# VectorE in a graph layer's message stage: one-hots four tiles ahead instead of eight, transposed sums added two steps later

### Which function is being tuned?

```python
m_in = jnp.concatenate([h[src], h[dst], edge_attr], axis=1)
m = relu(m_in @ eW1 + eb1) @ eW2 + eb2
agg = jax.ops.segment_sum(m, dst, num_segments=h.shape[0])
h_upd = relu(concat([h, agg], axis=1) @ nW1 + nb1) @ nW2 + nb2
x = layernorm(x + layer_norm(h + h_upd, ln_gamma, ln_beta))
```

### What does the change do?

VectorE begins with one call of `hots` instead of two, and at every fourth step makes the one-hots of the tiles four ahead, not eight. The four adds of an octet come at the steps 5 to 8 after its last tile, not 3 to 6. ScalarE's and TensorE's loops get two more empty steps at the end. Everything else stays in place.

```diff
         for j in range(4):
-            add_at.setdefault(last + 3 + j, []).append(4 * o + j)
+            add_at.setdefault(last + 5 + j, []).append(4 * o + j)
...
                         hots(0)
-                        hots(4)
                         for s in range(n_tiles):
                             join(s)
-                            if s % 4 == 0 and s + 8 < n_tiles:
-                                hots(s + 8)
+                            if s % 4 == 0 and s + 4 < n_tiles:
+                                hots(s + 4)
...
-                        for s in range(n_tiles + 8):
+                        for s in range(n_tiles + 10):
                             if s < n_tiles:
                                 for b in start_at.get(s + LEAD, []):
                                     square(b)
...
-                        for s in range(n_tiles + 8):
+                        for s in range(n_tiles + 10):
                             if s + PB - 1 < n_tiles:
                                 prod(s + PB - 1)
```

### Where does the old version spend its time?

One profiled execution on the slowest core, in us unless ns is written; L12 is line 12 of the kernel. 1 busy time (PEld: TensorE's weight loads), 2 busy tenths in 40 slices (PEclk: granted clock), 3 DMA queues, 4 the chain that ended last, 5 costly groups with the idle time before them and its releaser, 6 DMA issues. The chain is left out here.

```text
span 1361.5 us, 21414 instructions
## 1 busy us (share of the span) xinstructions
PE 1137.4 (84%) x4757; PEld 516.4 (38%) x4757; DVE 777.7 (57%) x2205; ACT 671.0 (49%) x1668; POOL 767.5 (56%) x649
## 2 busy tenths in 40 slices
PE   5477768776899438979999999999998899699996
PEld 4344333332666313433222222222333333255654
DVE  8398989898434066205555555555565566133354
ACT  2346544544323125346777777667887787110011
POOL 0178888888888501414777777767766563212222
PEclk9768988889999769989999999999999899799998
DMA  9678877778878487676888888888999785100000
GB/s 338 249 119 128 140 118 122 117 111 122 125 115 118 55 272 245 230 263 184 252 252 253 254 255 271 262 261 261 287 277 259 225 266 160 27 24 24 26 16 33
DMA packets 134057, 242.15 MB, mean 178 GB/s; under 512 B 23492, under 2 KB 72005, under 8 KB 133148
## 3 DMA queue, kind: packets, MB, share of 16 engines
q0 software_dynamic: 62512, 136.01, 43.0%
q1 hardware_dynamic: 70444, 94.28, 23.2%
q10 hardware_dynamic: 960, 10.35, 1.9%
HBM read 184.00 MB, written 56.56 MB: 177 GB/s over the span
## 5 line engine op out<-in xcount | busy, mean ns | idle before, releaser
L1424 PE MATMUL ps_p_ma<-rhs_ma,lhs_ma 97*128 97x512 f32 x784 | 404.5, 626 | 31.2 <-DVE gatA L1275 15.2
L1202 POOL DMA_INDIRECT gatA<-A_scratch,sci x324 | 309.9, 957 | 180.0 <-PE ps_s_ma L1435 83.1
L830 POOL DMA_INDIRECT table_scratch<-msg_q,idx_q x204 | 331.0, 1623 | 87.1 <-issue 60.6
L1361 ACT ACTIVATE gatA<-gatA 128x512 f32<-128x512 f32 x324 | 200.4, 618 | 114.7 <-DVE gatA L1275 114.6
L1275 DVE TENSOR_TENSOR gatA<-ps_p_ma,gatA 128x512 f32<-128x512 f32 x324 | 214.3, 679 | 57.1 <-PE ps_p_ma L1424 56.7
L1424 PEld LDWEIGHTS ps_p_ma<-rhs_ma,lhs_ma 97*128 97x128 f32 x784 | 122.2, 190 | 270.0 <-issue 182.6
L750 PE MATMUL ps_k_d<-kr_d,lw_d 128*128 128x250 f32 (+3 forms) x376 | 148.4, 515 | 65.9 <-DVE M L608 33.9
L1293 DVE TENSOR_TENSOR M<-ps_s_ma,M 128x128 f32 x264 | 74.9, 284 | 133.1 <-PE ps_s_ma L1441 130.2
L1351 ACT ACTIVATE lhs_ma<-drow_ma,nwin 32x128 f32<-32x128 int32 (+1 forms) x264 | 116.1, 440 | 13.3 <-DMA drow_ma<-in_dst_row 13.3
L750 PEld LDWEIGHTS ps_k_d<-kr_d,lw_d 128*128 128x128 f32 x376 | 71.0, 218 | 116.8 <-ACT lw_d L672 57.5
L686 ACT COPY msg_q<-ps_m_q 128x1024 f32<-128x1024 f32 x51 | 51.6, 1012 | 120.8 <-DMA table_scratch<-msg_q,idx_q 72.1
(11 more groups left out here) (154 smaller groups left out, 1457.3 us busy)
## 6 DMA issues: line engine op xcount, KB each, us to landing
rhs_ma<-B_scratch SPq DMA_DIRECT2D x264, 64.0 KB, 3.3
srow_q<-in_src_row SPq DMA_DIRECT2D x51, 256.0 KB
lhs_ma<-in_eaT SPq DMA_DIRECT2D x98, 128.0 KB
table_scratch<-M ACTq DMA_DIRECT2D x3, 3328.0 KB, 17.3
win_q<-xk_scratch SPq DMA_DIRECT2D x204, 32.0 KB
A_scratch<-wts SPq DMA_DIRECT2D x25, 256.0 KB, 2.0
B_scratch<-wts SPq DMA_DIRECT2D x25, 256.0 KB, 3.5
drow_ma<-in_dst_row SPq DMA_DIRECT2D x98, 64.0 KB
```

What stands on the lines that cost most here:

```text
L830: pool.indirect_dma_start(table[table_of[i]][:, :], bass.IndirectOffsetOnAxis(ap=idx[:, i % (4 * IQ):i % (4 * IQ) + 1], axis=0), msg[:, s, ...
L1202: pool.indirect_dma_start(gat(t), None, A_d[:, :], bass.IndirectOffsetOnAxis(ap=sci[:, t:t + 1], axis=0)).then_inc(m_gat[t % NGAT], 16)
L1361: act.activation(gat(t), gat(t), ACT.Relu).then_inc(m_relu, 1)
L1424: pe.matmul(ps_p[:, t % PB, :], lhs[0:SW + EA + 1, t % (4 * NQ), :], rhs[0:SW + EA + 1, b % 8, :], start=True, stop=True).then_inc(m_prod, 1)
```

### What were the times without the change?

| | |
|---|---|
| time | 1362.1 us (1361.83 to 1362.78) |
| profiled execution | 1363.36 us, span 1361.5 us |
| TensorE busy | 1137.4 us (84%) |
| VectorE busy | 777.7 us (57%) |
| ScalarE busy | 671.0 us (49%) |
| GpSimd busy | 767.5 us (56%) |

### Did it help?

Faster: a run takes 2.7% less time than it did.

The changed kernel takes 1326.8 us (median of 6 runs, 1321.0 to 1331.5) against 1362.0 us before: a ratio of 0.9733, with a 95% interval of 0.9708 to 0.9757. The profiled execution took 1328.24 us with a span of 1326.4 us.

The account below looks back on a forecast made before the run. The prediction took TensorE to set the message stage's pace, with only its idle gaps to win: 1362.1 us, minus 18 us behind VectorE's joins, plus 4 us for later loads, gives 1348 us, range 1342 to 1359 us.

Parts of the forecast that it names:

- what makes TensorE wait, and that the change ends it: Message stage: VectorE waits 2.22 us for transposes before its next join, idling TensorE 0.39 us; nearly all such idle time closes.
- only its remaining gaps can be won: Message stage: TensorE is busy 77.4 and 75.3 of 80 us; VectorE's joins own 18.0 us of its idle time.
- the one-hots as a part without a price of its own: Octets of eight tiles: one-hots made eight tiles ahead wait for just-issued sums; four ahead ask for older sums; no separate size.
- two more buffers are enough: Adds two joins later: TensorE finds two more free buffers, two products of about 1 us each, against a 0.39 us gap.
- I give back about 4 us: Message stage loads: DMA share is already 0.97 in one window; a faster TensorE shortens every load's lead, costing about 4 us.
- The way to 1370 us: lhs_ma loads: eight further waits like the 3.2 us cost 26 us against 18 won; slower by over 0.2%: chance 0.07.

### Why was the prediction wrong in size and right in direction?

**Right: what makes TensorE wait, and that the change ends it.** The prediction said that VectorE came too early to its adds (and, eight tiles ahead, to its one-hots), stood waiting for TensorE's own later work, and so freed the next product buffers too late. The trace after has 0.2 us of TensorE's idle time before products in the octets of eight tiles and none of it behind the joins. That VectorE waits was not what cost the time, but where: with the one-hots alone moved it idled 120.1 us before the adds, with the adds alone moved 109.8 us before the one-hots, and each half brought its gain all the same. With both moved its waits for sums and transposes also became shorter (80.3 us between 600 and 920 us, against 132.5 us before). In their place came 24.9 us of waits for gathered rows, of which there had been none; the octets show no loss by them, most of them still take 9.70 us.

**Wrong: "only its remaining gaps can be won", 18.0 us.** This is the step that failed. It took the idle time that the profile writes before TensorE's products for the price of the late joins. The main cause of the measured gain is a larger loss, hidden in TensorE's busy time: an octet of eight tiles took 10.85 us from start to start and takes 9.70 us, so 1.15 us were lost in each, of which 0.29 us were shown as idle. The 31 intervals between the 32 octets give 31 x 1.15 = 35.7 us; measured between the first and the last transposes, 338.6 - 303.3 = 35.3 us.

Why busy time hides it can be counted in one place. A product is two matmuls. Ten product matmuls that wait for nothing took 4.39 us from start to start, 0.44 us each, while a single one is shown with a length of 0.59 us. In a stream the last 0.15 us or so of what the profile draws lie under the next matmul; when the next is late, they lie open and count as busy. The late product behind the transposes started 1.32 us after the one before it, instead of about 0.87 us: 0.45 us lost, of which 0.29 us were shown as idle. The Trainium skill warns of this measure in "Perfetto Trace Analysis", section "Identifying the Most-Contended Engine": the busy share of matmuls does not tell well how close a kernel is to its limit, because matmuls are pipelined. The traces agree: 39.0 of 40 us busy before with 136 matmuls, 40.0 us after with 151. The Trainium skill adds in "Perfetto Trace Analysis", section "Tensor Engine Instruction (MATMUL, LD_WEIGHTS)", that the profiler estimates the end of a matmul and does not observe it; no run here could test that.

**Wrong: the one-hots as a part without a price of its own.** No idle time of TensorE stood behind them, so the sum held nothing for them. With the one-hots moved alone the kernel took 1343.8 us, about 19 us less than before. They had delayed a product and, through ScalarE's copy of the sums, the transposes: the two products ahead of the transposes took 2.29 us with the early one-hots and 1.82 us without. With the adds moved alone the kernel took 1336.8 us; they gave the rest of the octet, 0.64 of 1.16 us.

**Right: two more buffers are enough.** The prediction said that with the adds two steps later TensorE finds two more free buffers, which cover VectorE's wait. Even one more was enough. With the adds one step later instead of two, the kernel took 1326.6 us, and the octet 9.70 us, the same as the full change.

**Right in kind, wrong in size: "I give back about 4 us" to late loads.** The prediction said that a faster TensorE shortens the lead of every load. The octets of four tiles fell from 5.69 to 5.07 us wherever no load was late; over 34 of them that is 34 x 0.62 = 21 us. All of it was given back: the stretch took 200.1 us before and 202.0 us after. The waits for lhs_ma rose to 13.6 us, and ScalarE waited 31.1 us for the row loads, which made the transposes wait 9.6 us. Behind the longer waits TensorE also ran more slowly: its granted clock was 0.92 and 0.91 in the two windows from 960 to 1040 us, while the kernel before had 1.00 in these octets but for one window of 0.91. A part of the late loads is the order of issue: with the features' loads put ahead of the rhs_ma loads and the row loads on ScalarE's queue, the same bytes took the kernel from 1326.8 to 1315.0 us. How much of the rest belongs to full DMA engines (share 1.04 between 920 and 960 us) is open; fewer bytes were not tried.

The sum as it came out, from the two profiled executions: 1.6 us up to the first octet, 35.3 us in the octets of eight, -1.9 us in the octets of four, 0.1 us behind them: 35.1 us. The range was too narrow because both of its ends were built on the shown idle time. The way to 1370 us, late loads that cost more than the change wins, did not come: late loads cost what the octets of four could have won, and little beyond it. Its price was misread besides: it counted the 3.2 us of waits for lhs_ma as one wait, while they were four, the longest of 2.2 us.

### What carries over to other kernels?

Price a wait of TensorE by the spacing of its starts, late against undisturbed, not by the idle time before it; here TensorE was shown 97% busy, and the octet still became 10.6% shorter. When an engine that frees buffers for another must wait for that other, put the wait where enough buffers are already free: count what the waiting engine's partner can start in the meantime. Here one product (0.87 us undisturbed) did not cover the 1.32 us until the next buffer had been joined and two did, so that one step more was all it took. Before counting such a gain in full, look at the order in which one queue issues the loads of the faster loop.

### What did the runs show of the hardware that was not expected?

- A wait of ScalarE or VectorE can cost TensorE time without any idle time shown there: 0.47 us in each octet of eight lay wholly in busy time.
- Loads in one queue were issued one after another: four of rhs_ma, whose addresses are read from a table and which wait for their own buffers, took 3.53 us, and lhs_ma, 0.53 us, left only behind them. Moving it ahead took TensorE's waits for it from 13.6 us to nothing, but part of the lateness went to the row loads, which had stayed in that queue (TensorE's waits for ScalarE's copies rose from 9.6 to 18.8 us). With these in another queue as well, the copies' waits fell to 4.1 us.
- After longer waits TensorE ran at the lower of its two clock levels (1.2 instead of 2.4 GHz) for a while. In the changed kernel the granted clock was 0.83 between 980 and 1000 us, and behind a wait of 2.75 us two products that take 1.98 us at full clock took 3.78 us; with the features' loads ahead and the row loads on ScalarE's queue they took 3.75 us behind a wait of 9.2 us. In the changed kernel again, behind a wait of 1.95 us at 973 us they took 1.98 us. A late load in the octets of four can thus cost more than its wait.

```profile
993.75 1.11 PE L1440 MATMUL ps_s_ma<-ident,sst_ma 128*128 128x128 f32 x4 [2.75 <-ACT sst_ma L1366]
995.28 3.78 PE L1423 MATMUL ps_p_ma<-rhs_ma,lhs_ma 97*128 97x512 f32 x4 [0.41 <-DMA lhs_ma<-in_eaT]
```
